# Attention as a loop of two sequences a round, expert loads after it, and row writes that each wait for the fourth-last

## The chip, the cores and the metric

The kernel runs on one core of a Trainium2 chip. The metric is device time in microseconds, from the start of the program to its end on the chip. The core has four engines that compute and one that mostly issues transfers: TensorE (PE in the profile, its weight loads PEld), VectorE (DVE), ScalarE (ACT), GpSimd (POOL) and SyncE (SP). Each runs its own instruction stream in order; they meet at semaphores.

## The reference

Eight sequences of 512 tokens, 128 features, pass two layers. The change lies in the first one: attention on the normalised rows, then a router, and a gate that a mixture of eight experts (two for each token) computes from the same normalised rows.

```python
x = L0_attn_x                      # (8, 512, 128)
xn = _layernorm(x, axis=-1)
s = attention(xn, Wq, Wk, Wv, Wo)  # 2 query heads, one key and value head, rotary, causal
g = _silu(experts(xn, ...))
x = x + s * g
...
# attention
k = apply_rope(x @ Wk.T)
v = x @ Wv.T
q = apply_rope(jnp.einsum('btd,hkd->bhtk', x, Wq))
scores = jnp.einsum('bhtk,bsk->bhts', q, k) * HS ** (-0.5)
w = softmax(where(causal, scores, -inf))
out = einsum('bhts,bsk->bhtk', w, v) -> (B, T, 2 * HS) @ Wo.T
# experts: router, two best of eight, gates are their softmax values
probs = softmax(x @ router_w.T);  token_probs, probs_idx = top_k(probs, 2)
for each expert: y = gelu(x @ wg.T + bg) * (x @ w1.T + b1);  acc += (y @ w2.T + b2) * gate
```

The second layer (a convolution, a gated recurrence, a memory and a feed-forward part) follows for all rows and is not touched, except that one of its weights, WDN, is loaded elsewhere in the program.

## The kernel before, in words

The program is written by hand, engine by engine, and the order of each engine's instructions is the order of its text. It has three stages. First all rows are loaded, normalised, transposed into XNT (128 features x 4096 tokens) and sent through the router. Then comes the attention, sequence by sequence. Then the experts work on 71 tiles of 128 rows, sorted by expert, and the second layer's first sequences are woven into their last tiles; the rest of the second layer ends the program.

**Attention.** A sequence is four tiles of 128 query rows and two heads, so eight steps k, in the order `STEPS = [(3, 0), (0, 0), (3, 1), (0, 1), (2, 0), (1, 0), (2, 1), (1, 1)]` (tile, head). A step runs through the engines: TensorE makes scores (L878, and the causal mask by a small product, L880), VectorE the negated row maximum (`row_max`, L1456), ScalarE the exponent with its row sum (`exponent`, L1934), TensorE turns the result (`turn`, L894), ScalarE copies it back (`turned`, L1943), TensorE weighs the values with it (`weigh`, L918). TensorE runs these as a pipeline: in step k it makes the scores of k, turns k-1 and weighs k-2. Beside them it projects the next sequence (`project`: three parts with q and k, L859, and part 3 with values times output weights in CVO, L866, for which the rows XNT are the stationary operand). VectorE applies the rotary tables (`rope_begin`, `rope_end`, L1412 to L1439), the reciprocal of the row sum (`denominator`) and joins the two heads (`combine`, L1449). ScalarE copies the values out (`values`) and scales head 0 (`head0`, L1959). All eight sequences are written out in the program; sequences 0 and 1 differ from the rest in some branches.

**Routing.** In sequences 0 and 1 VectorE and GpSimd sort the tokens by expert: `choose` and `mark` find the two experts of each token, `count` (TensorE) and `offsets`, `tile_ends`, `carries`, `later_tiles` find each token's place, `slots` (GpSimd) writes the row numbers into SLOT. `ends_passed`, then TensorE's and ScalarE's `tile_experts`, make TEXP, the expert of each of the 71 tiles. GpSimd then writes the normalised rows to their slots in slots_x in memory, 64 row-indexed writes of 128 rows (`send_rows`, L660), in bursts of four: the first of a burst waits for the first three of the burst before it to land, the last for the fourth.

**SyncE** issues all plain transfers from one queue, in order. In the attention it paces itself by counting projections (`proj_full`, four a sequence, PACE = 11). It first waits for TEXP (r_texp) and loads the first four experts (`load_expert`, L493, 256 KB each), then SPARE and W2E (eight loads of 256 KB each), B2E (512 KB) and WUP, WGT, WDN (256 KB each). Then it waits for all row-indexed writes and loads the first rows back (`load_tiles`, XG, four transfers for two tiles).

**The join.** On TensorE, `finish(7)` puts the first expert matmul (`c_gate(0)`, L996) ahead of the last three pieces of attention; VectorE turns the rows of XG for it (`c_turn`, L1505). `c_step` is one expert tile on each engine; tiles 4 to 31 run as a loop of four tiles a round on the hardware's loop instruction, the others are written out.

Of the kernel before, what the change touches and what calls it, by code (L numbers as in the profile page):

```python
# [26 lines left out]
P = 128  # L27
# [3 lines left out]
E, F = 8, 512  # L31
# [61 lines left out]
def build(nc, t, out):  # L93
    ctx = ExitStack()
    with ctx:
# [34 lines left out]
        WDN = sb("WDN", [P, FC, P])  # L130
        SCL = sb("SCL", [P, 2])
# [305 lines left out]

        def plain_bank(b, part):

            return B[0] if b == 1 else B[part % 2]  # L440

        def swapped_bank(b, part):

            return B[1] if b == 1 else B[2 + part % 2]
# [15 lines left out]
        def _(sp):  # L460
# [34 lines left out]
            sp.wait_ge(r_texp, 1)  # L495
            sp.wait_ge(r_gate1, 1)
            sp.wait_ge(zero_out, 16 * 8)
            for n in range(PACE, PACE + WBUFS):
                sp.wait_ge(proj_full, n)
                load_expert(n - PACE, n - PACE)  # L500
            for e in range(E):
                sp.wait_ge(proj_full, PACE + WBUFS + e)
                sp.dma_start(SPARE[:, e, :], t["wgu"][:, e, F:2 * F]).then_inc(ld_moe, 16)
            sp.wait_ge(r_slot, 2)
            for e in range(E):
                sp.wait_ge(proj_full, PACE + WBUFS + E + e // 2)
                sp.dma_start(W2E[:, e, :, :], t["w2"][:, e, :, :]).then_inc(ld_moe, 16)
            sp.wait_ge(proj_full, 4 * (NSEQ - 1))
            sp.dma_start(B2E[:], t["b2"].partition_broadcast(P)).then_inc(ld_moe, 16)
            sp.dma_start(WUP[:], t["wup"]).then_inc(ld_up, 16)  # L510
            sp.dma_start(WGT[:], t["wgt"]).then_inc(ld_up, 16)
            sp.dma_start(WDN[:], t["wdn"]).then_inc(ld_up, 16)

# [53 lines left out]
        def _(pool):  # L567
# [83 lines left out]
            def send_rows(k, group, burst):  # L651

                for i in range(SCAT_BURST):
                    n = group * SCAT_BURST + i
                    if burst and i == 0:
                        for j in range(SCAT_BURST - 1):
                            pool.wait_ge(scat[j], 16 * burst)
                    if burst and i == SCAT_BURST - 1:
# [145 lines left out]
        def _(pe):  # L804
# [38 lines left out]
            def project(b, u, part):  # L843

                xt = XNT[:, b * SEQ:(b + 1) * SEQ]
# [3 lines left out]
                if part == 0 and b == 0:  # L849
                    pe.wait_ge(ld_wqk, 16 * 2)  # L850
                free = 4 * b + (part if b == 1 else {0: 0, 1: 0, 2: 1, 3: 2}[part])
                if free > 0:
                    pe.wait_ge(proj_free, free)
                if b == 1 and part == 1:
                    pe.wait_ge(r_cnt_out, 1)
                if part == 3 and b == 0:
                    pe.wait_ge(cvo_done, 1)
                if part < 3:
                    mm = pe.matmul(plain_bank(b, part)[:], WQK[:, part, :], xt, start=True, stop=True)  # L859
                    if b < 2:  # L860
                        mm = pe.matmul(swapped_bank(b, part)[:], WQS[:, part, :], xt, start=True, stop=True)
                else:
                    for i in (2, 3, 0, 1):
                        if i == 0:
                            pe.wait_ge(proj_free, 4 * b + 3)
                        mm = pe.matmul(B[i // 2][:, (i % 2) * 2 * P:(i % 2 + 1) * 2 * P], xt[:, i * P:(i + 1) * P],  # L866
# [30 lines left out]
            def weigh(b, u, k):  # L897
# [16 lines left out]
                if b == 1 and k == 4:  # L914
# [20 lines left out]
            def attend(b, u, first=False, last=False):  # L935
                for k in range(NS):
                    scores(b, u, k)
                    if b == 0 and k == 1:
# [4 lines left out]
                    if b == 0 and k == 2:  # L943
# [1381 lines left out]
```

## Time and profile before

| | us |
|---|---|
| median of three runs | 517.9 |
| the three runs | 517.84, 517.90, 522.20 |
| the profiled execution's own time | 517.42 |
| its span, first to last instruction | 515.6 |
| granted clock of TensorE, mean | 1.000 |

The profile is one execution. Its span lies 1.8 us under that execution's own time, and that time 0.5 us under the median. Times below are counted from the span's start. In the timeline a line is a run of like instructions: start, length, engine, line, what is written from what, how many; in brackets the idle time of that engine just before it and what ended it. Matmul ends are modelled and overlap the next start.

### The profile page before, as it was taken

The numbers are of one execution on the slowest core, as the hardware profiler recorded it, in microseconds if no ns is written. First come the engines' busy times: TensorE is split into PE (matmuls) and PEld (weight loads), VectorE is DVE, ScalarE is ACT, GpSimd is POOL, SyncE is SP. The second block draws the span as 40 slices with busy tenths as digits, with TensorE's granted clock in tenths as the row PEclk, the third lists the DMA queues.
The fourth block names the chain that finished last, engine by engine and source line by source line (L and its number), as shares of the span: only waits on it lengthen the run. The fifth ranks groups of instructions, "written<-read, shape, count | busy, mean of one in ns | idle before, by whom it ended". The sixth has DMA issues, their size and how long they took to land.

```text
span 515.6 us, 12322 instructions
## 1 busy us (share of the span) xinstructions
PE 504.1 (98%) x3148; PEld 382.9 (74%) x3149; DVE 385.2 (75%) x1110; ACT 310.9 (60%) x828; POOL 242.1 (47%) x251
## 2 busy tenths in 40 slices
PE   9998999999999999999999999999999999999997
PEld 5765677777777899999999989999845545554544
DVE  6777878977784567667777888868777798788654
ACT  4644555465647765665667678666667657656621
POOL 4522567665654133333346654734637646523400
PEclk9999999999999999999999999999999999999999
DMA  8920033335521865555587656565210000000001
GB/s 258 400 82 1 17 93 114 103 104 164 147 76 44 96 156 146 134 147 151 132 230 200 170 145 165 134 164 143 71 46 21 22 1 20 22 1 22 22 5 36
DMA packets 85284, 54.19 MB, mean 105 GB/s; under 512 B 53088, under 2 KB 70016, under 8 KB 85104
## 3 DMA queue, kind: packets, MB, share of 16 engines
q1 hardware_dynamic: 80912, 44.66, 33.8%
q0 software_dynamic: 4320, 8.92, 4.8%
q8 instruction: 22, 0.36, 0.3%
q14 instruction: 30, 0.25, 0.2%
HBM read 37.82 MB, written 15.74 MB: 104 GB/s over the span
## 4 chain that ended last, share of the span: by engine, by line
PE 68%; POOL 9%; DMA 9%; issue 8%; DVE 4%; ACT 1%; DVEq 0%; SPq 0%; POOLq 0%; ACTq 0%
PE bank L996 12%; PE bank L1014 12%; PE bank L1005 11%; DMA slots_x<-XR,SLOT 8%; POOL slots_x L660 7%; PE bank L1127 5%; PE bank L1133 5%; PE bank L1159 5%; PE bank L1066 1%; PE bank L1107 1%; POOL RSTD L580 1%; PE bank L1100 1%; PE bank L1084 1%; PE bank L1088 1%; PE bank L1094 1%
## 5 line engine op out<-in xcount | busy, mean ns | idle before, releaser
L696 POOL DMA_INDIRECT rows_y<-YO,W1E x71 | 73.3, 1033 | 104.1 <-DVE YO L1530 100.4
L2031 ACT ACTIVATE AR<-bank,BGT 128x128 f32<-128x128 f32 x284 | 81.0, 368 | 67.5 <-PE bank L996 67.5
L1547 DVE SCALAR_TENSOR_TENSOR AR<-bank,B1T,AR 128x128 f32<-128x128 f32 x284 | 79.8, 343 | 13.0 <-ACT AR L2031 11.3
L660 POOL DMA_INDIRECT slots_x<-XR,SLOT x64 | 63.2, 988 | 35.6 <-DMA slots_x<-XR,SLOT 18.7
L996 PE MATMUL bank<-AR,WGE 128*128 128x128 f32 x568 | 76.2, 277 | 1.7 <-DVE AR L1505 1.2
L1014 PE MATMUL bank<-W2E,AR 128*128 x568 | 75.1, 276 | 0.3 <-DVE AR L1547 0.3
L1005 PE MATMUL bank<-AR,WGE 128*128 128x128 f32 x568 | 75.1, 275 | 0.0
L996 PEld LDWEIGHTS bank<-AR,WGE 128*128 128x128 f32 x568 | 69.4, 192 | 5.4 <-issue 4.3
L1014 PEld LDWEIGHTS bank<-W2E,AR 128*128 128x128 f32 x568 | 69.2, 192 | 0.5 <-issue 0.5
L1005 PEld LDWEIGHTS bank<-AR,WGE 128*128 128x128 f32 x568 | 69.2, 192 | 0.0
L1934 ACT ACTIVATE AR<-bank,AR 128x512 f32<-128x512 f32 (+1 forms) x64 | 33.8, 528 | 56.5 <-DVE AR L1456 56.5
L1456 DVE TENSOR_REDUCE AR<-bank 128x1 f32<-128x512 f32 (+1 forms) x64 | 31.1, 488 | 25.9 <-PE bank L880 25.5
L918 PE MATMUL bank<-AR 128*128 128x128 f32 x320 | 47.6, 280 | 1.2 <-ACT AR L1943 0.9
L1966 ACT ACTIVATE WGE<-SPARE 128x512 f32 x71 | 45.6, 642 | 0.3 <-issue 0.2
L878 PE MATMUL bank<-AR 128*128 128x128 f32 (+3 forms) x128 | 45.1, 435 | 0.0
L918 PEld LDWEIGHTS bank<-AR 128*128 128x128 f32 x320 | 40.8, 192 | 3.6 <-ACT AR L1943 2.6
L1505 DVE STREAM_TRANSPOSE AR<-XG 128x128 f32<-128x128 f32 x71 | 21.9, 309 | 24.4 <-PE bank L1005 15.8
L894 PEld LDWEIGHTS bank<-CST,AR 128*128 128x128 f32 x160 | 19.3, 141 | 22.6 <-issue 11.2
L1656 DVE SCALAR_TENSOR_TENSOR AR<-AR,VEC 128x512 f32<-128x512 f32 x40 | 34.1, 852 | 1.3 <-issue 0.2
L2148 ACT ACTIVATE W1E<-bank 128x512 f32<-128x512 f32 x32 | 19.0, 593 | 24.5 <-PE bank L1127 24.5
L1127 PE MATMUL bank<-AR,WGT 128*128 128x512 f32 x64 | 32.8, 593 | 0.4 <-DVE AR L1662 0.4
L1133 PE MATMUL bank<-AR,WUP 128*128 128x512 f32 x64 | 32.7, 592 | 0.0
(220 smaller groups left out, 894.1 us busy)
## 6 DMA issues: line engine op xcount, KB each, us to landing
WGE<-in_wgu SPq DMA_DIRECT2D x71, 256.0 KB
XG<-slots_x SPq DMA_DIRECT2D x140, 32.0 KB
slots_x<-W1E SPq DMA_DIRECT2D x7, 585.0 KB, 8.1
X<-in_x SPq DMA_DIRECT2D x8, 256.0 KB, 4.7
SPARE<-in_wgu SPq DMA_DIRECT2D x8, 256.0 KB
W2E<-in_w SPq DMA_DIRECT2D x8, 256.0 KB
XR<-rows_y SPq DMA_DIRECT2D x8, 256.0 KB, 3.4
XNT<-rows_y SPq DMA_DIRECT2D x8, 256.0 KB, 4.0
```

What stands on the lines that cost most here:

```text
L660: pool.indirect_dma_start(out=slots_x, out_offset=bass.IndirectOffsetOnAxis(ap=SLOT[:, k, n:n + 1], axis=0), in_=XR[:, n, :], in_offset=No ...
L696: pool.indirect_dma_start(out=rows_y, out_offset=bass.IndirectOffsetOnAxis(ap=DST[:, j:j + 1], axis=0), in_=YO[q % 2][:], in_offset=None). ...
L878: pe.matmul(bank[:, 0:(i + 1) * P], QT[u][h][:, i * P:(i + 1) * P], QT[u][2][:, 0:(i + 1) * P], start=True, stop=False)
L918: mm = pe.matmul(reg, PT[k % 2][:, j * P:(j + 1) * P], U[u][:, j, h * P:(h + 1) * P], start=(j == 0), stop=(j == i))
L996: mm = pe.matmul(B[1 + u][:, c * P:(c + 1) * P], WB[:, q, c * P:(c + 1) * P], XT[u], start=True, stop=True)
L1005: mm = pe.matmul(B[3 + u][:, c * P:(c + 1) * P], WU[:, u, c * P:(c + 1) * P], XT[u], start=True, stop=True)
L1014: mm = pe.matmul(B[5 + u][:, 0:P], HT[u][:, c, :], W2E[:, bass.ds(e, 1), c, :], start=(c == 0), stop=(c == FC - 1))
L1127: pe.matmul(B[5 - 3 * (c % 2)][:], WGT[:, c * P:(c + 1) * P], H2, start=True, stop=True).then_inc(d_g, 1)
L1133: pe.matmul(B[6 - 3 * (c % 2)][:], WUP[:, c * P:(c + 1) * P], H2, start=True, stop=True).then_inc(d_u, 1)
L1547: s = dve.scalar_tensor_tensor(out=HT[u][:, c, :], in0=B[3 + u][:, c * P:(c + 1) * P], scalar=B1T[:, bass.ds(e, 1), c], in1=ZB[u][:, c, :] ...
L1966: act.activation(WU[:, u:u + 1, :], SPARE[:, bass.ds(e, 1), :], ACT.Copy).then_inc(c_wu, 1)
L2031: act.activation(ZB[u][:, c, :], B[1 + u][:, c * P:(c + 1) * P], ACT.Gelu, bias=BGT[:, bass.ds(e, 1), c]).then_inc(c_gelu, 1)
```

## The change

The six sequences 1 to 6 become a hardware loop of three rounds of two sequences on TensorE, VectorE and ScalarE; sequences 0 and 7 stay written out. In the loop the sequence number is a register, so counts and addresses are computed from it, and the stationary rows of part 3 come from a copy that ScalarE makes (`staged`) in STAGED, which is the memory of WDN; WDN is loaded when all projections are done. What belonged to sequence 1 alone moves: `later_tiles` and `gates` into sequence 0, `ends_passed` and both `tile_experts` into sequence 7; in sequence 0 the routing steps follow the rotary steps. SyncE waits for TEXP and loads the first four experts only after B2E, and starts SPARE and W2E four projections earlier. Each row-indexed write waits for the landing of the fourth-last.

```diff
+        STAGED = WDN[:].rearrange("p c d -> p (c d)")
...
+        def at(b, n):
+
+            return isinstance(b, int) and b == n
...
-            sp.wait_ge(r_texp, 1)
             sp.wait_ge(r_gate1, 1)
             sp.wait_ge(zero_out, 16 * 8)
-            for n in range(PACE, PACE + WBUFS):
-                sp.wait_ge(proj_full, n)
-                load_expert(n - PACE, n - PACE)
             for e in range(E):
-                sp.wait_ge(proj_full, PACE + WBUFS + e)
+                sp.wait_ge(proj_full, PACE + e)
                 sp.dma_start(SPARE[:, e, :], t["wgu"][:, e, F:2 * F]).then_inc(ld_moe, 16)
             sp.wait_ge(r_slot, 2)
             for e in range(E):
-                sp.wait_ge(proj_full, PACE + WBUFS + E + e // 2)
+                sp.wait_ge(proj_full, PACE + E + e // 2)
                 sp.dma_start(W2E[:, e, :, :], t["w2"][:, e, :, :]).then_inc(ld_moe, 16)
             sp.wait_ge(proj_full, 4 * (NSEQ - 1))
             sp.dma_start(B2E[:], t["b2"].partition_broadcast(P)).then_inc(ld_moe, 16)
+            sp.wait_ge(r_texp, 1)
+            for n in range(WBUFS):
+                load_expert(n, n)
             sp.dma_start(WUP[:], t["wup"]).then_inc(ld_up, 16)
             sp.dma_start(WGT[:], t["wgt"]).then_inc(ld_up, 16)
+            sp.wait_ge(proj_full, 4 * NSEQ)
             sp.dma_start(WDN[:], t["wdn"]).then_inc(ld_up, 16)
...
                 for i in range(SCAT_BURST):
                     n = group * SCAT_BURST + i
-                    if burst and i == 0:
-                        for j in range(SCAT_BURST - 1):
-                            pool.wait_ge(scat[j], 16 * burst)
-                    if burst and i == SCAT_BURST - 1:
+                    if burst:
                         pool.wait_ge(scat[i], 16 * burst)
...
-                xt = XNT[:, b * SEQ:(b + 1) * SEQ]
+                xt = XNT[:, bass.ds(b * SEQ, SEQ)]
...
+                elif part == 3 and not at(b, 1):
+                    pe.wait_ge(cvo_done, b)
...
-                        mm = pe.matmul(B[i // 2][:, (i % 2) * 2 * P:(i % 2 + 1) * 2 * P], xt[:, i * P:(i + 1) * P],
+                        rows = xt if at(b, 0) or at(b, 1) else STAGED
+                        mm = pe.matmul(B[i // 2][:, (i % 2) * 2 * P:(i % 2 + 1) * 2 * P], rows[:, i * P:(i + 1) * P],
                                        CVO[:].rearrange("p h d -> p (h d)"), start=True, stop=True)
...
-                if b == 1 and k == 4:
+                if at(b, NSEQ - 1) and k == 0:
                     tile_experts()
...
-            for b in range(1, NSEQ):
-                attend(b, b % 2, last=b == NSEQ - 1)
+            with pe.Fori(0, NSEQ // 2 - 1) as i:
+                attend(i * 2 + 1, 1)
+                attend(i * 2 + 2, 0)
+            attend(NSEQ - 1, 1, last=True)
...
                     row_max(b, k)
-                    if b == 0 and k == 1:
+                    if at(b, 0) and k == 1:
+                        choose(0)
                         mark(0)
                         choose(1)
...
-                    if b == 0 and k == 4:
-                        offsets()
-                    if b == 0 and k == 5:
-                        tile_ends()
-                    if b == 0 and k == 6:
-                        carries()
                     if k in (5, 6):
                         combine(b, k - 5)
                     if k in (1, 2) and not first:
                         combine(b - 1, k + 1)
-                    if k in ROPE_AT[b == 0] and not last:
-                        rope_begin(b + 1, ROPE_AT[b == 0].index(k))
-                    if k - 1 in ROPE_AT[b == 0] and not last:
-                        rope_end(b + 1, 1 - u, ROPE_AT[b == 0].index(k - 1))
-                    if b == 1 and k == 0:
+                    if k in ROPE_AT[at(b, 0)] and not last:
+                        rope_begin(b + 1, ROPE_AT[at(b, 0)].index(k))
+                    if k - 1 in ROPE_AT[at(b, 0)] and not last:
+                        rope_end(b + 1, 1 - u, ROPE_AT[at(b, 0)].index(k - 1))
+                    if at(b, 0) and k == 4:
+                        offsets()
+                    if at(b, 0) and k == 5:
+                        tile_ends()
+                    if at(b, 0) and k == 6:
+                        carries()
+                    if at(b, 0) and k == 7:
                         later_tiles()
-                    if b == 1 and k == 1:
                         gates()
-                    if b == 1 and k == 2:
+                    if at(b, NSEQ - 1) and k == 0:
                         ends_passed()
...
-            choose(0)
             attend(0, 0, first=True)
-            for b in range(1, NSEQ):
-                attend(b, b % 2, last=b == NSEQ - 1)
+            with dve.Fori(0, NSEQ // 2 - 1) as i:
+                attend(i * 2 + 1, 1)
+                attend(i * 2 + 2, 0)
+            attend(NSEQ - 1, 1, last=True)
...
+            def staged(b):
+
+                act.activation(STAGED, XNT[:, bass.ds(b * SEQ, SEQ)], ACT.Copy).then_inc(cvo_done, 1)
...
-                if b == 1 and c == 2:
+                if at(b, NSEQ - 1) and c == 0:
                     tile_experts()
...
                     exponent(b, k)
+                    if not (first or last) and k == 5:
+                        staged(b + 1)
...
-            for b in range(1, NSEQ):
-                attend(b, b % 2, last=b == NSEQ - 1)
+            with act.Fori(0, NSEQ // 2 - 1) as i:
+                attend(i * 2 + 1, 1)
+                attend(i * 2 + 2, 0)
+            attend(NSEQ - 1, 1, last=True)
```

## Rows read from the trace of the kernel before

**Rows 1.** The page: engines over the span; what was moved in 40 slices (GB/s).

```profile
PE 504.1 (98%) x3148; PEld 382.9 (74%) x3149; DVE 385.2 (75%) x1110; ACT 310.9 (60%) x828; POOL 242.1 (47%) x251
...
GB/s 258 400 82 1 17 93 114 103 104 164 147 76 44 96 156 146 134 147 151 132 230 200 170 145 165 134 164 143 71 46 21 22 1 20 22 1 22 22 5 36
```

**Rows 2.** A steady sequence: stretch, length, busy of each engine, clock, DMA share, GB/s.

```profile
116.83:133.66 16.83, 16.64 (x99) 11.99 (x100) 13.71 (x33) 9.56 (x30) 10.11 (x12) 1.00 0.53 162
```

**Rows 3.** Timeline of TensorE in this sequence.

```profile
129.60 1.16 PE L918 MATMUL bank<-AR 128*128 128x128 f32 x8 [0.16 <-ACT AR L1943]
...
133.51 0.94 PE L918 MATMUL bank<-AR 128*128 128x128 f32 x6
```

**Rows 4.** The join: chain in order of time (start, length), then TensorE's timeline.

```profile
164.54 2.80 DMA XG<-slots_x
...
167.82 1.13 PE L996 MATMUL bank<-AR,WGE 128*128 128x128 f32 x8 [0.29 <-DVE AR L1505]
```

**Rows 5.** All row-indexed writes, line L660.

```profile
L660 POOL DMA_INDIRECT slots_x<-XR,SLOT x64: 958/967/1414, 59.1 to 160.4; - x64
...
  DMA slots_x<-XR,SLOT: 18.7, 16
...
DMA to landing us min/median/max: 2.3/2.5/5.1
```

**Rows 6.** Timeline of ScalarE and SyncE: TEXP, the first expert load; head0 of sequence 7.

```profile
68.19 0.20 ACT L1949 ACTIVATE TEXP<-bank 1x71 int32<-1x71 f32 x1
...
69.10 0.35 SPq L493 DMA_DIRECT2D WGE<-in_wgu  x1
...
160.75 0.37 ACT L1959 ACTIVATE AR<-bank,AR 128x128 f32<-128x128 f32 x1
```

**Rows 7.** Timeline of SyncE's queue: issues; last, WDN's time to landing.

```profile
137.43 0.42 SPq L510 DMA_DIRECT2D WUP<-in_wup  x1
137.90 0.43 SPq L511 DMA_DIRECT2D WGT<-in_wgt  x1
...
163.16 2.73 SPq L518 DMA_DIRECT2D XG<-slots_x  x4
...
263.52 0.37 SPq L493 DMA_DIRECT2D WGE<-in_wgu  x1
...
264.38 0.37 SPq L493 DMA_DIRECT2D WGE<-in_wgu  x1
...
WDN<-in_wdn SPq DMA_DIRECT2D x1, 256.0 KB, 6.0
```

**Rows 8.** Timeline of ScalarE: a sequence's sixth step; a copy of 128x512.

```profile
132.51 0.47 ACT L1934 ACTIVATE AR<-bank,AR 128x256 f32<-128x256 f32 x1 [1.13 <-DVE AR L1456]
...
132.98 0.48 ACT L1943 ACTIVATE AR<-bank 128x384 f32<-128x384 f32 x1
...
165.16 0.63 ACT L1966 ACTIVATE WGE<-SPARE 128x512 f32 x1
```

**Rows 9.** Expert tiles, looped, then unrolled: stretches; VectorE's bias add and scaling.

```profile
205.10:216.03 10.93, 10.93 (x97) 10.79 (x96) 7.66 (x29) 6.74 (x21) 3.87 (x4) 1.00 0.59 144
...
254.46:265.18 10.72, 10.72 (x98) 10.72 (x98) 7.76 (x30) 6.75 (x21) 3.87 (x4) 1.00 0.71 180
...
206.64 0.29 DVE L1530 TENSOR_SCALAR YO<-YB,W1E 128x128 f32<-128x128 f32 x1 [0.23 <-DVE YB L1521]
...
265.48 0.28 DVE L1521 TENSOR_TENSOR YB<-bank,B2E 128x128 f32<-128x128 f32 x1
265.87 0.29 DVE L1530 TENSOR_SCALAR YO<-YB,W1E 128x128 f32<-128x128 f32 x1
```

**Rows 10.** Timeline of TensorE and VectorE around the first border of sequences.

```profile
49.14 1.13 PE L866 MATMUL bank<-CVO,XNT 128*128 128x256 f32 x4 [1.11 <-DVE AR L1418]
...
61.40 0.33 PE L894 MATMUL bank<-CST,AR 128*128 128x128 f32 x1 [0.71 <-ACT AR L1934]
...
52.87 0.69 DVE L1456 TENSOR_REDUCE AR<-bank 128x1 f32<-128x512 f32 x1 [2.79 <-PE bank L880]
```

## What was predicted before the run

> **What bounds the kernel now.** I read the engine totals first. TensorE is busy 504.1 of 515.6 us, every other engine 75% or less [rows 1]; but that is an average over three stages, so I went to the stage that the edit touches: the attention, some 27 to 171 us. Its steady sequences (one of them stands here) take 16.83 us and TensorE is busy 16.64 of them, at the full granted clock [rows 2], and the one gap the timeline marks in such a sequence is 0.16 us [rows 3]. So in the attention whatever delays TensorE is paid in full, and nothing that leaves TensorE alone can pay. The chain of waits puts the row-indexed writes on the path to the end, for some 100 us. The reader should distrust that. While the writes ran TensorE was in the attention all the time, and the chain reaches it through one join: last write landed, row loads, turn on VectorE, first expert matmul at 167.82, for which TensorE had been idle 0.29 us [rows 4]. The two arms are equal within 0.3 us; the writes' arm happened to end last.
>
> **Paced writes.** GpSimd spent 18.7 us waiting for landings, in 16 waits; one write takes 0.97 us plus 0.30 to the next, a landing 2.3 to 5.1 us, median 2.5 [rows 5]. Waiting for the fourth-last gives a landing 4 x 1.27 = 5.1 us from issue to need, so I expect nearly all of the 18.7 us to go and the last write near 145 to 150 instead of 160.4. Its worth by the join is at most 0.29 us, since TensorE is then late on its own attention. In the changed kernel it is worth nothing, for SyncE issues the row loads after another wait (below). I book 0. Behind each of these waits stand only the later writes and GpSimd's work for the experts.
>
> **The first expert loads move behind the attention.** The tile-to-expert table TEXP was written at 68.2 us, in sequence 1, and the first four expert weights were loaded from 69.1 us on [rows 6]. Now TEXP is made in the last sequence: TensorE counts it ahead of the first weighing of sequence 7, ScalarE copies it ahead of that sequence's first head0, which stood at 160.75 [rows 6]. So TEXP is there at 160.75 + 0.20 = 160.95. SyncE waits for it with everything else queued behind: four expert loads, WUP, WGT, WDN, then the row loads XG, the tags and all later experts. Its steps: 68.39 to 69.10, or 0.71 us, from TEXP to the first issue [rows 6]; 0.86 us from one expert load to the next, 0.37 for the last [rows 7]; three issues of 0.47 us spacing [rows 7]. So 160.95 + 0.71 + 3 x 0.86 + 0.37 + 3 x 0.47 and some 0.1 for the gaps and the passed waits = 166.1, against 163.16 now [rows 7]: XG goes out 3.0 us later. TensorE can't hide that: in its program the first expert matmul stands before the last three pieces of attention. Lower bound 3.0. Upper: seven transfers of 256 KB lie ahead of XG in the same queue. WDN took 6.0 us to land behind the same neighbours plus B2E [rows 7]; if it does again it lands at 171.6, and XG 1.4 us after it (XG's last issue ended at 165.89, it landed at 167.34 [rows 4, 7]), so the matmul starts near 173.5 and the loss is 5.7. I take 3.5, nearer the lower end, as nothing else uses the queue then and the page shows 400 GB/s in the slice from 12.9 to 25.8 us [rows 1], at which 1.8 MB take 4.6 us. The WUP and WDN data themselves are needed 200 us later; the four experts are needed from 167.8 on and land first.
>
> **The staged copy.** Sequences 1 to 6 gain a ScalarE copy of 128x512 floats into STAGED, written between the sixth exponent and the fifth turned copy. A copy of that size from on-chip memory takes ScalarE 0.63 us [rows 8]. ScalarE is only 60% busy, but the place matters. It is in order; the exponent of that step waited for VectorE until 132.51, the turned copy followed at 132.98 and ended at 133.46 [rows 8], and TensorE began the weighing that needs it at 133.51 [rows 3]. There is no slack: the copy shifts that weighing by 0.58. The ScalarE wait of 1.13 us just before can't take it, since it comes earlier in program order. Bounds: 0, if TensorE were late there for another reason, and 0.63. I take 0.58 x 6 = 3.5. TensorE's new wait on cvo_done, two steps later, then finds the copy done.
>
> **The loop.** Six sequences become three rounds of two on TensorE, VectorE and ScalarE, with two back edges. This kernel's expert loop shows the price: a round of four tiles takes 10.93 us in the loop and 10.72 unrolled, TensorE full in both [rows 9]: 0.21 each, so 0.4. Semaphore counts and addresses now come from registers. In the expert loop TensorE and ScalarE show nothing for that; VectorE shows 0.23 us between a bias add and the scaling after it, with no marked gap unrolled (265.76 to 265.87) [rows 9]: 0.12 where a wait on its own result and a computed address come together. Here that form is combine. One combine a sequence lies in the VectorE work ahead of the fourth row maximum, whose lateness is behind TensorE's 0.16 us gap (the exponent after it holds up the turned copy that TensorE waits for [rows 3]), so I book one: 0.12 x 6 = 0.7. Bounds: 0, and all four in a sequence, 2.9.
>
> **The routing in sequence 0.** VectorE takes the rotary steps before offsets, tile_ends and carries, and later_tiles and gates leave sequence 1; later_tiles waits for two GpSimd results with the row maximum of sequence 1 behind it. TensorE's gaps there come to 3.13 us in seven pieces, the largest 1.11 in sequence 0 and 0.71 in sequence 1 [rows 10]. The second of these goes with the VectorE work taken out of sequence 1. The first, a wait for the last rotary step (L1418), stays: the second rotary step must now wait for its projection, which waits for the count, and offsets and tile_ends follow in its place, ahead of the last one. Gain 0 to 3.1; I take 0.7. The first write starts somewhat earlier, as POS no longer waits for sequence 1's first maximum (VectorE idle 2.79 us before it, at 52.87 [rows 10]). The earlier SPARE and W2E loads touch no engine.
>
> **The sum.** 517.42 (the profiled execution: span 515.6 and 1.8 around it) + 3.5 + 3.5 + 0.4 + 0.7 - 0.7 + 0 = 524.8. The median of the three runs lies 0.5 above the profiled one, so 525.3.
>
> **Rivals.**
> A. The copy and the registers are covered. For this speaks that the mean use of ScalarE and VectorE is 57% and 82% of a sequence [rows 2]; it decides if TensorE reaches the fifth weighing 0.6 us later than now for another cause, such as a back edge or a late maximum, that both would share. Then only loads and loop remain: 517.9 + 3.5 + 0.4 - 0.7 = 521.1.
> B. Not slower: the reordered routing. If the rotary step really comes 1.1 us sooner and sequence 1's VectorE no longer delays TensorE, all 3.13 us of gaps close; that pays from the point where the XG loads and the copy together cost less than 3 us, which asks both for A's cover and for XG at its lower bound: 517.9 - 3.1 + 3.0 + 0.4 = 518.2. Against it: offsets and tile_ends still precede the last rotary step.
> C. The back edge costs far more than in the expert loop. The expert loop's 0.21 us is for short bodies, 29 recorded instructions of VectorE and 21 of ScalarE a round [rows 9]; here it is two sequences of 33 and 30 [rows 2]. If an engine had to fetch its code anew at the two back edges, each would cost TensorE what a small transfer takes to land, 2.3 to 5.1 us [rows 5], or 4.6 to 10.2 in all; I take the lower end, as code has no queue ahead of it: 525.3 + 4.6 = 529.9. Against it stands the 0.21 itself.
> The Trainium skill's "Runtime: NRT & Kernel Launch", section "Instruction fetch mechanics", speaks for C and against the change: "A taken branch whose target isn't in the current 2-page window forces a DMA fetch of the target page before execution can continue". The trace agrees only so far as the expert loop's back edge stays in the window, at 0.21 us; by the rule the result would be C's, if these longer bodies fall out of it.
> D. The writes are not sped up: with four always in flight each lands later and the waits return. The end stays near 160 and still lies before the new issue of XG at 166: the forecast's time, so it changes no chance.
>
> **How the numbers follow.** Forecast 0.54 (own range 522.5 to 528), A 0.20, B 0.08, C 0.18. Low 518.5 cuts off B's better half and the case in which everything pays; high 530.5 covers XG at its late bound or C. 1% of 517.9 is 5.2 us, about what a measurement of this kernel tells from no change (one of the three runs lay 4.3 us above the others): the borders are 512.7 and 523.1. Faster than that needs a gain that no row shows: 0.03. Within: A, B and the forecast's low edge, 0.28. Slower: 0.69.
>
> **What would show it.** In the profile after: writes at a spacing of 1.27 us and almost no wait for landings; yet the first expert matmul stays late, idle about 3 us on XG, with WGE, WUP, WGT, WDN issued just before XG; a gap near 0.5 us on the weighing of the fifth step, released by ScalarE's turned copy behind a copy into WDN; sequences of 17.4 to 17.6 us; some 0.2 us at two back edges. I am wrong if the steady sequence stays at 16.83, if XG lands before 168, or if TensorE stands still for microseconds at a back edge.

## The result, and the profile after

The changed kernel takes 523.06 us (median of 42 runs, 521.09 to 524.91), the kernel before 518.29 us in the 42 beside them: ratio 1.0079, 95% interval 1.0066 to 1.0093. It is slower by 0.8%, on the forecast's side and inside its range, 2.2 us under the forecast of 525.3. The kernel before itself ranged from 517.2 to 525.8 us beside some of the runs below, which is why some ratios have wide intervals; where it did, I compare the medians of the changed kernels with each other. These come partly from different sets of runs and chips: a second set of the changed kernel took 523.64, so between sets a difference of less than some 0.6 us says nothing. Ratios go by fast runs alone, which leaves out, among others, one execution of routing_only (below) at 642.89 us and a granted clock of 0.752. The profiled execution took 522.94 us, its span 520.9, which is 5.3 more than before.

The engine totals of the changed kernel, and the row of TensorE's granted clock in 40 slices:

```profile
PE 503.9 (97%) x3148; PEld 385.0 (74%) x3149; DVE 385.0 (74%) x1110; ACT 315.1 (60%) x834; POOL 243.0 (47%) x251
...
PEclk9999999999999899999999999999999999999999
```

TensorE's busy time is the same as in [rows 1] to 0.2 us, so by the total the 5.3 us are idle time; but a product at half clock and a wait inside a group count as busy, so the split has to be read stage by stage. The only dip of the clock is the slice from 169 to 182 us: the join.

**The attention.** A steady sequence (length, busy time of each engine, clock, DMA share, GB/s), the answer to [rows 2]:

```profile
100.06:117.12 17.06, 16.52 (x101) 12.07 (x100) 13.76 (x33) 10.21 (x31) 13.24 (x15) 1.00 0.54 163
```

TensorE in one such sequence, third weighing, fifth weighing and the value projection behind it; then ScalarE ahead of the fifth weighing ([rows 3] and [rows 8]):

```profile
129.24 1.15 PE L923 MATMUL bank<-AR 128*128 128x128 f32 x8 [0.23 <-ACT AR L1955]
...
133.59 0.94 PE L923 MATMUL bank<-AR 128*128 128x128 f32 x6 [0.31 <-ACT AR L1955]
...
134.85 1.95 PE L871 MATMUL bank<-CVO,WDN 128*128 128x256 f32 x8
...
132.07 0.47 ACT L1946 ACTIVATE AR<-bank,AR 128x256 f32<-128x256 f32 x1 [1.13 <-DVE AR L1463]
...
132.54 0.62 ACT L1913 ACTIVATE WDN<-XNT 128x512 f32 x1
133.06 0.48 ACT L1955 ACTIVATE AR<-bank 128x384 f32<-128x384 f32 x1
```

The gap at the fifth weighing is there, released by the turned copy behind the copy into WDN. It is 0.31 to 0.38 and not 0.58, and a sequence grows by only 0.23. Two things take the rest. The copy holds ScalarE for 0.52 (132.54 to 133.06, the next start), not for the 0.63 of its row. The Trainium skill's "ScalarE: Activation LUTs", section "What ACT_TABLE_LOAD costs", lets one activation overlap the next by some 0.09; the trace agrees, 0.62 - 0.52 = 0.10. And the value projection, two groups later, took longer in the kernel before:

```profile
134.77 2.25 PE L866 MATMUL bank<-CVO,XNT 128*128 128x256 f32 x8
```

2.25 against 1.95 for the same eight products: a wait of 0.30 inside the group, which no bracket marks, and which the later start now covers. By line the trace names it: the weight loads of L866 in this group stood idle for 0.4 us until VectorE's last rotary step (L1436), and those of L871 in the changed kernel not at all.

The row-indexed writes, the answer to [rows 5]:

```profile
L662 POOL DMA_INDIRECT slots_x<-XR,SLOT x64: 958/967/1356, 56.4 to 142.5; - x64
...
  DMA slots_x<-XR,SLOT: 1.8, 6
```

1.8 us of waiting are left of 18.7, and the last write starts 17.9 us sooner. In sequence 0 the large gap stayed and the 0.71 after it is gone ([rows 10]):

```profile
49.13 1.99 PE L871 MATMUL bank<-CVO,XNT 128*128 128x256 f32 x8 [1.08 <-DVE AR L1425]
```

The third weighing of sequence 1 starts at 60.85 instead of 61.88, and sequence 2 at 69.17 instead of 70.27: a lead of 1.1 us with one copy made, 1.3 without it. Six times 0.23 is 1.4, so TensorE ends the pieces of attention ahead of the join at the same time as before, 167.58.

**The join.** TEXP on ScalarE, then SyncE's queue ([rows 6, 7]):

```profile
160.77 0.20 ACT L1961 ACTIVATE TEXP<-bank 1x71 int32<-1x71 f32 x1
...
161.67 2.80 SPq L498 DMA_DIRECT2D WGE<-in_wgu  x4
164.52 0.42 SPq L514 DMA_DIRECT2D WUP<-in_wup  x1
...
165.46 0.43 SPq L517 DMA_DIRECT2D WDN<-in_wdn  x1
166.07 2.08 SPq L523 DMA_DIRECT2D XG<-slots_x  x4
```

The chain of waits (start, length, what), then TensorE's timeline ([rows 4]):

```profile
167.70 4.23 DMA XG<-slots_x
...
171.96 0.32 DVE AR L1512
```

```profile
166.96 0.61 PE L923 MATMUL bank<-AR 128*128 128x128 f32 x4
172.42 1.99 PE L1003 MATMUL bank<-AR,WGE 128*128 128x128 f32 x8 [4.84 <-DVE AR L1512]
...
174.63 1.89 PE L923 MATMUL bank<-AR 128*128 128x128 f32 x10
176.35 1.06 PE L1012 MATMUL bank<-AR,WGE 128*128 128x128 f32 x8
178.50 1.13 PE L1003 MATMUL bank<-AR,WGE 128*128 128x128 f32 x8 [1.09 <-DVE AR L1512]
```

TensorE stands still for 4.84 us where it stood for 0.29. XG is issued at 166.07, to the tenth when the forecast had it and 2.9 us later than before. From its first issue to its landing go 5.86 us (166.07 to 171.93), where 4.18 went before (163.16 to 167.34): 1.7 more. And the eight products behind the idle time take 1.99 us, not 1.13. The stretches behind the join and one round of the expert loop:

```profile
172.40:174.50 2.10, 2.08 (x10) 2.10 (x11) 0.00 (x0) 0.00 (x0) 0.00 (x0) 0.52 0.70 32
174.50:177.00 2.50, 2.50 (x18) 2.50 (x17) 0.70 (x2) 2.05 (x5) 0.00 (x0) 0.72 1.43 20
204.00:214.82 10.82, 10.82 (x99) 10.79 (x98) 7.65 (x28) 6.76 (x20) 3.87 (x4) 1.00 0.59 145
```

The granted clock is the seventh column: 0.52, about the lower of its two levels, 1.2 GHz, then 0.72. From the first expert product to the second group of them (172.42 to 176.35) go 3.93 us; before they took 2.74. A round of the expert loop takes 10.82 us and took 10.93 [rows 9]. The first of the seven takes 10.72 in both, as the unrolled tiles do; the difference comes in the rounds behind a back edge, and the seven together take 75.64 instead of 76.55.

The span of +5.3 splits as: idle time at the join 4.84 - 0.29 = 4.55; half clock 3.93 - 2.74 = 1.2; the idle time at the second expert tile 1.09, which was 0.70, 0.4; attention 0.0 (+1.4 copy, -1.3 routing); expert loop 75.64 - 76.55 = -0.9. Sum 5.3.

### The profile page after: what moved, and what is told of

It is laid out like the page before. It is cut to its first block, busy times and chain, and to the rows that moved or that the text cites. A ratio compares the mean times of both kernels' runs of the same rounds, so it can differ in the third digit from the quotient of the medians.

```text
span 520.9 us, 12610 instructions
## 1 busy us (share of the span) xinstructions
PE 503.9 (97%) x3148; PEld 385.0 (74%) x3149; DVE 385.0 (74%) x1110; ACT 315.1 (60%) x834; POOL 243.0 (47%) x251
## 4 chain that ended last, share of the span: by engine, by line
PE 87%; DVE 6%; issue 3%; ACT 2%; SPq 1%; DMA 1%; DVEq 0%; ACTq 0%; POOL 0%; POOLq 0%
PE bank L1003 13%; PE bank L1021 12%; PE bank L1012 12%; PE bank L1134 5%; PE bank L1140 5%; PE bank L923 5%; PE bank L1166 5%; PE bank L883 4%; PE bank L863 3%; PE bank L871 3%; PE bank L812 2%; PE bank L899 2%; PE bank L1073 1%; DVE AR L1463 1%; PE bank L1114 1%
## 5 line engine op out<-in xcount | busy, mean ns | idle before, releaser
L1955 ACT ACTIVATE AR<-bank 128x512 f32<-128x512 f32 (+1 forms) x64 | 27.5, 430 | 11.0 <-issue 6.6
```

## The experiments

The theory after the result (**J**): the loss lies at the join. SyncE's wait for TEXP delays XG, TensorE stands still, and what follows runs at half clock. The rival (**L**, S in the first text below): the attention itself, loop, copy and registers, makes the loss, and a lead at the join would be lost elsewhere.

**The row loads ahead of the wait for TEXP** (rows_first, the changed kernel with this block moved up; it stood behind the three weight loads):

```diff
+            for i in range(SCAT_BURST):
+                sp.wait_ge(scat[i], 16 * 2 * NT // SCAT_BURST)
+            load_tiles(0, 0, 2)
+            sp.dma_start(TAGS[:, 0:TAGS_FIRST, :], slots_x_t[:, 0:TAGS_FIRST, P:ROW]).then_inc(tags_ld, 16)
+            load_tiles(2, 1, 2)
...
             sp.wait_ge(r_texp, 1)
             for n in range(WBUFS):
                 load_expert(n, n)
```

> The row loads (both XG loads and the tags) and their wait for the row-indexed writes are issued ahead of the wait for TEXP; nothing else is edited. Theory J: the loss of the change lies at the join, where XG waits behind TEXP, four expert loads and three weight loads. Then XG goes out when the writes have landed, near 145 us, the first expert matmul starts within 0.5 us of the end of the attention at full granted clock, and the time falls by the 4.6 us of added idle, 1.2 us of half clock and 0.4 us of the second gap: about 516.7. Rival S: the loss lies in the six longer sequences (6 x 0.23 us) and in the late expert weights, which would stop TensorE in the next tiles instead; then the gap moves to the expert loads and the time stays above 521.

Measured 517.32 us (12 runs, 517.07 to 517.99), ratio 0.9926 [0.9891, 0.9962]; 5.7 us under the changed kernel, 0.6 above the 516.7 expected. SyncE and TensorE:

```profile
145.15 1.82 SPq L514 DMA_DIRECT2D XG<-slots_x  x4
...
161.86 3.33 SPq L498 DMA_DIRECT2D WGE<-in_wgu  x4
...
167.88 1.13 PE L1003 MATMUL bank<-AR,WGE 128*128 128x128 f32 x8
...
172.76 1.13 PE L1003 MATMUL bank<-AR,WGE 128*128 128x128 f32 x8 [1.09 <-DVE AR L1512]
```

No idle time before the first expert product, full clock behind it, sequences unchanged. J holds and L falls: loop, copy and the late expert loads are all still there, and the loss is gone. The copy's 1.4 us is not free for that; the routing's 1.3 and the expert loop's 0.9 offset it. And the 1.09 at the second tile stayed, so its 0.4 is not the join's. A second set on another chip gave 517.22 (12 runs); the changed kernel with its bursts back (below) took 523.11 on that chip, 5.9 more:

> The changed kernel with the loads of XG and the tags ahead of SyncE's wait for TEXP, once more, beside the kernel with both edits on the same chip. Join theory: 517.3 and no idle time of TensorE at the first expert matmul; rival (loop, copy and registers make the loss): 521 or more.

**Only the three other weights behind XG** (ups_last): the loads of WUP, WGT and WDN moved down, behind the tags.

```diff
-            sp.dma_start(WUP[:], t["wup"]).then_inc(ld_up, 16)
-            sp.dma_start(WGT[:], t["wgt"]).then_inc(ld_up, 16)
-            sp.wait_ge(proj_full, 4 * NSEQ)
-            sp.dma_start(WDN[:], t["wdn"]).then_inc(ld_up, 16)
...
+            sp.dma_start(WUP[:], t["wup"]).then_inc(ld_up, 16)
+            sp.dma_start(WGT[:], t["wgt"]).then_inc(ld_up, 16)
+            sp.wait_ge(proj_full, 4 * NSEQ)
+            sp.dma_start(WDN[:], t["wdn"]).then_inc(ld_up, 16)
```

> WUP, WGT and WDN are issued after the row loads and the tags; the wait for TEXP and the expert loads stay ahead of XG. It parts the join's loss into issue order, bytes ahead in the queue, and the wait for TEXP. If only SyncE's issue time counts, XG goes out 1.5 us earlier (164.6) and the time falls by 1.5 us, to 521.4. If the 0.75 MB ahead of it count as well, XG lands 4.2 us after its issue as in the kernel before, near 168.8, the gap shrinks from 4.8 to about 1.7 us and most of the half clock goes: 518.5 to 519.5. If the four expert loads alone hold the queue, the landing stays near 171 and the time at 522.

Measured 519.85 (12 runs, 518.90 to 522.71), ratio 0.9978 [0.9940, 1.0016]:

```profile
165.18 1.83 SPq L519 DMA_DIRECT2D XG<-slots_x  x4
...
170.14 1.88 PE L1003 MATMUL bank<-AR,WGE 128*128 128x128 f32 x8 [2.07 <-DVE AR L1512]
```

XG is issued 0.9 us sooner and the first expert product starts 2.3 us sooner: 1.4 us of the loss was the landing of XG behind 768 KB of weights that nobody needed yet (4.47 us from its first issue, 165.18 to 169.65, instead of 5.86). In the profiled execution the clock fell all the same after 2.07 us of idle time (1.88 for the eight products). But of the twelve executions only this one (521.40 us) and two others (520.71, 522.71) have a mean granted clock of 0.996 or 0.997; the other nine have 0.999 or 1.0, at 518.90 to 520.40 us. So in most executions of this kernel the clock hardly fell or didn't, and the median holds that gain too; there is no trace of such an execution.

**The clock by itself** (warm): 20 products of constants ahead of the first expert product, so TensorE works while XG is on its way. They write nothing that is used.

```diff
+                keep_warm(2, 20)
                 c_gate(0)
```

> Twenty bf16 products of ones (128x512) into a free bank are put ahead of the first expert matmul, to keep TensorE at work while it waits; all waits stay. Theory: the granted clock fell to 0.52 and 0.72 in the 4.6 us after the gap because TensorE stood still, and that is 1.2 us of the loss: the first expert matmuls take 1.1 instead of 2.0 us, the stretch from them to the second expert matmuls takes 2.7 instead of 3.9 us, and the time falls by 1.2 us to 521.7. Rival: that stretch is long for its waits, the clock stays what it is or doesn't matter, and the time stays at 522.9.

```profile
167.65 4.48 PE L812 MATMUL bank<-ONB 128*128 128x512 bf16 x20
172.48 1.13 PE L1003 MATMUL bank<-AR,WGE 128*128 128x128 f32 x8 [0.36 <-DVE AR L1513]
...
177.38 1.13 PE L1003 MATMUL bank<-AR,WGE 128*128 128x128 f32 x8 [1.09 <-DVE AR L1513]
```

The first expert product starts where it did (172.48), at full clock, and the second tile follows 4.90 us later instead of 6.08: the half clock's price is 1.2 us. Median 522.12 (12 runs, 521.34 to 522.97), ratio 1.0031 [0.9997, 1.0064]; 0.9 under the changed kernel. As that was timed in another set, the price rests on the trace, and the median agrees with it.

**The copy in another place** (copy_early): ScalarE copies the rows before the third exponent of the sequence, where it waits for VectorE, and not after the sixth.

```diff
-                    exponent(b, k)
-                    if not (first or last) and k == 5:
+                    if not (first or last) and k == 2:
                         staged(b + 1)
+                    exponent(b, k)
```

> The copy into STAGED is issued ahead of the third exponent, where ScalarE waits 1.49 us for a row maximum, not behind the sixth. Theory: the 0.31 to 0.38 us gaps at the fifth weighing come from the copy's place alone; they go, the steady sequence is 16.83 to 16.9 us instead of 17.06, and the time falls by 1.0 to 1.4 us, to about 521.7. Rival: the longer sequence comes from counts and addresses in registers; then the sequence stays at 17.0 or more and the time within 0.4 us of 522.9.

Measured 523.28 (12 runs, 522.11 to 524.02), ratio 1.0038 [1.0003, 1.0073]: no gain. Yet the gap at the fifth weighing is gone and TensorE reaches the join 1.3 us sooner. It loses that there:

```profile
171.09 2.04 PE L1003 MATMUL bank<-AR,WGE 128*128 128x128 f32 x8 [4.78 <-DVE AR L1512]
...
173.35 2.34 PE L923 MATMUL bank<-AR 128*128 128x128 f32 x10
175.48 1.18 PE L1012 MATMUL bank<-AR,WGE 128*128 128x128 f32 x8
177.68 1.13 PE L1003 MATMUL bank<-AR,WGE 128*128 128x128 f32 x8 [1.02 <-DVE AR L1512]
```

The idle time is as long as before, since TEXP and so XG come sooner with the last sequence; the half clock lasts longer, and at the second expert tile 0.8 of the 1.3 us are left. The profiled span is 0.8 shorter, the median isn't; the profiled execution (522.14) is among the fastest of the twelve, and where a typical one loses the rest no trace shows.

**Both edits** (both): XG ahead of the wait for TEXP, and the copy before the third exponent.

> The changed kernel with two edits: SyncE's wait for the row-indexed writes and its loads of XG and the tags stand ahead of its wait for TEXP, and ScalarE's staged copy stands before the third exponent instead of after the sixth. If the copy's 0.23 us a sequence (six times, 1.4 in all) is a cost of its own that the late join had swallowed in the kernel with only the copy moved, it comes out here, where TensorE doesn't stand still at the join: 517.3 - 1.4 = 515.9, and sequences of 16.83 to 16.92 us. If the copy costs nothing that reaches the end: 517.3.

Measured 516.28 (12 runs, 515.55 to 517.86), 0.94 under the kernel with the loads alone on the same chip, ratio 0.9903 [0.9866, 0.9940]; the fastest kernel of this study. A value projection, the third weighing of sequence 6 and the join:

```profile
116.49 2.24 PE L871 MATMUL bank<-CVO,WDN 128*128 128x256 f32 x8
...
144.99 1.16 PE L923 MATMUL bank<-AR 128*128 128x128 f32 x8 [0.16 <-ACT AR L1955]
...
166.22 1.13 PE L1003 MATMUL bank<-AR,WGE 128*128 128x128 f32 x8
...
171.11 1.13 PE L1003 MATMUL bank<-AR,WGE 128*128 128x128 f32 x8 [1.09 <-DVE AR L1512]
```

From sequence 2, whose third weighing starts at 77.65, to sequence 6 it takes 16.84 us a sequence, (144.99 - 77.65) / 4, as before the change, and the value projection takes its 2.24 again: with the weighing in time its weight loads wait 0.4 us for VectorE's last rotary step (L1443 here), as they did. So the copy's place cost 1.4 us on the trace (span 513.5 against 514.9) and 0.94 in the medians; once the join no longer swallows it, it comes out. The expected 515.9 was 0.4 too low.

**The loop itself** (unrolled): the changed kernel with sequences 1 to 7 written out on all three engines.

```diff
-            with pe.Fori(0, NSEQ // 2 - 1) as i:
-                attend(i * 2 + 1, 1)
-                attend(i * 2 + 2, 0)
-            attend(NSEQ - 1, 1, last=True)
+            for b in range(1, NSEQ):
+                attend(b, b % 2, last=b == NSEQ - 1)
```

> The changed kernel with the six sequences written out again on TensorE, VectorE and ScalarE; the copy into STAGED, the late expert loads and all else stay. It prices the loop by itself. Forecast of the prediction: 0.4 us for two back edges and 0.7 us for registers on VectorE, so 1.1 us faster than the changed kernel. What the trace after suggests: nothing, as its six sequences are 17.06 us each with or without a back edge between them; then within 0.3 us of the changed kernel, save that the expert loop's rounds, 10.82 us after and 10.93 before, may return to 10.93 (7 x 0.11 = 0.8 us slower) if that is a matter of where its code lies. If the fetch of code at the back edge cost anything it would show as a gain of 2 us or more.

Measured 523.82 (4 runs, 523.61 to 524.57), ratio 1.0113 [1.0098, 1.0127]; the changed kernel again, on the same chip, 523.64 (4 runs, 522.43 to 524.39), 1.0115 [1.0100, 1.0131]:

> The changed kernel itself, on the same chip as the other three, so that they can be compared with it: 522.9 us, gap of 4.8 us ahead of the first expert matmul.

TensorE's fifth weighing in the unrolled kernel, then VectorE's second turn of rows for the experts in it:

```profile
116.45 0.94 PE L923 MATMUL bank<-AR 128*128 128x128 f32 x6 [0.38 <-ACT AR L1951]
...
178.57 0.31 DVE L1510 STREAM_TRANSPOSE AR<-XG 128x128 f32<-128x128 f32 x1 [0.75 <-issue]
```

and that turn in the changed kernel:

```profile
178.05 0.31 DVE L1512 STREAM_TRANSPOSE AR<-XG 128x128 f32<-128x128 f32 x1 [1.14 <-issue]
```

Sequences are 17.06 us long with and without the loop, and the gap is the same: back edges, registers and computed addresses cost TensorE nothing that lasts. What TensorE shows is 0.07 us a round: in the looped kernels the third weighing of a round's first sequence waits 0.23, in the unrolled one 0.16 as everywhere else, and by the fifth weighing the 0.07 is made up. What the looped form does show is 0.39 us once, in VectorE's issue on the way from the attention to the expert tiles (1.14 for 0.75); with a full clock that is the second gap, 1.09 for 0.70. Against that stand the expert loop's rounds, 10.94 here and 10.82 looped, 76.72 and 75.64 us for the seven: 1.1 in the loop's favour. In the nine traces with the attention looped they take 75.6 to 75.7, in the five without 76.5 to 76.7, so the difference comes with the loop, though nothing in either diff touches these rounds; by what way, no run here shows.

**The paced writes alone** (paced_only), the kernel before with:

```diff
-                    if burst and i == 0:
-                        for j in range(SCAT_BURST - 1):
-                            pool.wait_ge(scat[j], 16 * burst)
-                    if burst and i == SCAT_BURST - 1:
+                    if burst:
                         pool.wait_ge(scat[i], 16 * burst)
```

> The kernel before with the paced row writes alone. What I forecast for them: worth nothing beyond the 0.29 us by which the writes' arm ended last; the writes end near 147 us, the first expert matmul starts without a gap, and the time is 0 to 0.3 us below the kernel before. Theory W: the end of the bursts wanders from run to run, because each burst waits for its slowest landing, and with the two arms equal within 0.3 us every late end makes TensorE stand still and lose clock; that is why runs of the kernel before spread from 517.2 to 525.7 us. Then the paced kernel's runs lie within 1 us of each other near 517.5, as those of the kernel with the row loads first did (517.1 to 518.0), and its mean is 2 to 3 us below that of the kernel before. If the spread comes from anything else, this kernel spreads as the kernel before does.

Measured 517.95 against 517.87 for the kernel before (12 and 23 runs), ratio 1.0003 [0.9994, 1.0013], while the writes end 13.5 us sooner:

```profile
L657 POOL DMA_INDIRECT slots_x<-XR,SLOT x64: 958/967/1225, 59.0 to 146.9; - x64
...
  DMA slots_x<-XR,SLOT: 4.5, 8
```

Worth nothing by itself on this chip, as booked: TensorE is full until 167.5 in any case. The other question of this run, whether the bursts are what makes the kernel before spread, got no answer, as it did not spread on this chip (517.36 to 519.24). The reverse, the changed kernel with its bursts back (bursts):

> The changed kernel with the old rule of waits for the row-indexed writes (bursts of four). Join theory: the last write lands near 158, still before SyncE's issue of XG at 166, so the time stays that of the changed kernel, 523.0. If the new pacing is what gave part of the loss back, or took part of it: more than 1 us away from that.

```profile
L665 POOL DMA_INDIRECT slots_x<-XR,SLOT x64: 959/968/1360, 56.9 to 153.8; - x64
```

```profile
173.33 2.05 PE L1006 MATMUL bank<-AR,WGE 128*128 128x128 f32 x8 [5.29 <-DVE AR L1515]
```

523.11 (12 runs, 522.45 to 523.98), ratio 1.0041 [1.0006, 1.0077]: no change either, as the last write starts 12.7 us before XG is issued (166.54).

**The order of the routing alone** (routing_only): the kernel before with `choose(0)` behind two row maxima, the rotary steps ahead of `offsets`, `tile_ends` and `carries`, and `later_tiles` and `gates` in sequence 0, written as in the change's diff; `ends_passed` stays in sequence 1.

> The kernel before with the new order of the routing on VectorE alone (the first choice of experts behind two row maxima, rotary steps ahead of offsets, tile ends and carries, later_tiles and gates in sequence 0; ends_passed stays in sequence 1). I forecast 0.7 us of gain, between 0 and 3.1. The trace after suggests 1.3: sequence 2 began 1.1 us sooner although one copied sequence was 0.2 us longer. So the borders of the sequences come 1.3 us sooner, but the time falls by less, as the bursts then hold up the join: their end moves by the earlier start of the first write, some 2 us, so 0.3 to 1.3 us below the kernel before.

Measured 517.00 (11 runs, ten of them 516.48 to 517.67), ratio 0.9983 [0.9973, 0.9992], 0.9 under the kernel before on the same chip. One gap shrank from 0.71:

```profile
61.27 0.33 PE L898 MATMUL bank<-CST,AR 128*128 128x128 f32 x1 [0.45 <-ACT AR L1937]
```

Together with the paced writes (paced_routing):

> The kernel before with the new pacing of the writes and the new order of VectorE's routing steps, and nothing else of the change (no loop, no copy, expert loads where they were). If the two arms of the join were equal, each of these alone is held back by the other arm (pacing alone gave 0, the order alone 0.9): together then 517.9 - 1.3 = 516.6. If they only add up: 517.0. If the order's gain was a chance of that run: 517.9.

516.81 (12 runs, 516.27 to 518.11), ratio 0.9935 [0.9904, 0.9967]:

```profile
166.69 1.13 PE L997 MATMUL bank<-AR,WGE 128*128 128x128 f32 x8
```

The first expert product starts 1.13 us sooner than in [rows 4], without idle time. Whether the two together give more than their sum can't be told: 516.81 lies between the 516.6 and the 517.0. On this chip the kernel before spread over 8.6 us and this one over 1.8; whether the pacing does that was not tried alone there, and stays open. The clocks say where to look: of the 35 runs of the kernel before on this chip, the 17 up to 520.9 us have a mean granted clock of 0.999 or 1.0, the 18 from 521.73 us on 0.992 to 0.997, as nearly all runs of the changed kernel have. That fits a kernel before which, in half its runs there, also stands still at the join and loses the clock; there is no trace of such a run. On such a chip the change costs less: the changed kernel with bursts lies 0.4% above the kernel before.

## Why the prediction was right, and where its terms were off

The place and the mechanism held, and the sign, though 0.8% stays just within the 1% that I had called no change (0.28) and doesn't reach the slower (0.69): XG behind TEXP and seven transfers makes TensorE stand still at the join, and rows_first takes the whole loss away with that one edit. But the total came near partly by luck, as terms were off in both directions: the join 2.2 too low, copy and loop together 2.8 too high, and 1.5 us of gains in routing and expert loop not booked. By the number alone 523.06 lies a little nearer to rival A's 521.1 than to 525.3; it is the idle time at the join and the gap behind the copy that tell them apart.

- **Join: 3.5 booked, 5.7 measured.** The issue time of XG was right to the tenth (166.07 for 166.1). The step that failed is "I take 3.5, nearer the lower end, as nothing else uses the queue then": beside the 3.0 of later issue that left 0.5 for a slower landing, and behind the seven transfers it cost 1.7 (5.86 us from first issue to landing instead of 4.18). The idle time grew by 4.55, inside the bounds of 3.0 and 5.7 but not near the lower. The 1.4 us that the upper bound took from the kernel before, last issue's end to landing, was a poor measure: that last issue alone took 1.35 us. The first expert product of ups_last came 2.3 us sooner. The rest of the term was not in the sum at all: 1.2 us of half clock behind the idle time (warm).
- **Staged copy: 3.5 booked, 1.4 measured.** The step that failed is "There is no slack: the copy shifts that weighing by 0.58". It did shift the weighing, by 0.44 to 0.51 (129.24 to 133.59 against 129.60 to 133.51, and every other sequence 0.07 more), but 0.30 of that came back in the value projection, whose group held a wait for VectorE that the timeline doesn't mark. The sum had counted a shift of one group as a shift of the sequence. Rival A, the cover, was thus true of 2.1 of the 3.5 us, for a cause that it had not named.
- **Loop and registers: 1.1 booked, 0.4 measured, elsewhere.** Neither the 0.21 at a back edge nor the 0.12 for each `combine` shows in the length of a sequence; unrolled has the same. The 0.39 is VectorE's, once, behind the loop: the 0.4 at the second expert tile.
- **Rival C is refuted**: TensorE doesn't stand still at a back edge, and a sequence takes 17.06 us looped and unrolled; C had 4.6 us for it. The Trainium skill's "Runtime: NRT & Kernel Launch", section "Instruction fetch mechanics", makes a taken branch wait where its target lies outside the two pages at hand; the trace shows no such wait in these loops, TensorE's 0.07 us a round apart, and whether their bodies fall outside no run here shows.
- **Routing: 0.7 gained by forecast, 1.3 by the trace**, 0.9 alone. The gap of 0.71 went and that of 1.11 stayed, as told; of the five smaller ones only the 0.19 went. Rival B's 3.1 did not come.
- **Writes: 0 booked, 0 measured**, twice: alone where the kernel before does not spread (paced_only), and in the changed kernel (bursts). Rival D falls: 1.8 us of waits are left. The forecast's spacing of 1.27 us was too short: (142.5 - 56.4) / 63 = 1.37.
- **Not forecast at all:** 0.9 us gained in the expert loop.

Of the three signs that I had named as against me (sequences of 16.83, XG before 168, microseconds at a back edge) none came; sequences of 17.4 to 17.6 did not come either.

## What to carry to other kernels

Before a transfer is put behind a later event, list everything that its queue issues between that event and the first consumer, and put what the next stage needs first at the head; here the order of two blocks of loads was worth 5.7 us, and the loop cost almost nothing. A shift of one group is not yet a shift of its stage: compare the lengths of like groups behind it, as one of them may hold an unmarked wait that gives part of it back. When an engine is made to wait at a border, count also what the clock takes from the work just behind it, and judge an edit upstream of that border only once the border no longer waits.

## What the runs showed of the hardware

- In the traces TensorE came back at the lower clock after idle times of 2.07, 4.78, 4.84 and 5.29 us (eight products in 1.88 to 2.05 us instead of 1.13) and not after 0.36 (warm) or 1.09 us (1.13). It is not the same in every run: after 4.41 us (changed_again) the eight products took 1.35, as the clock fell only among them, and in nine of twelve runs of ups_last the mean clock was 0.999 or 1.0.
- The same expert loop took 10.82 or 10.94 us a round behind a back edge, depending on whether the attention ahead of it was looped.
- Four row loads of 128 KB in all landed 4.18 us after their first issue with no transfer issued just ahead of them in SyncE's queue (before), 4.47 us behind four transfers of 256 KB (ups_last) and 5.86 us behind seven (after).
